# An attention and FFN layer: the first unit's row maximum taken from sums and differences of key pairs, with all keys projected ahead of it

### Which function is being tuned?

```python
def attention(x, Wq, Wk, Wv, Wo):                 # H, KV, D = 8, 2, 64
    qg = x @ Wq
    q, gate = qg[..., :H * D], qg[..., H * D:]
    k, v = x @ Wk, x @ Wv
    q, k = rope(q), rope(k)                       # on the first 16 of 64 dimensions
    scores = einsum('bkgsd,bktd->bkgst', q, k) / sqrt(D)
    out = einsum('bkgst,bktd->bkgsd', softmax(scores), v)
    return (out * silu(gate)) @ Wo

x = layernorm(x + attention(x, ...))              # x: (2, 2048, 256), float32
h = bitlinear(x, w_fc) + gate * (x @ v.T @ fast_b.T @ u.T)
x = layernorm(x + bitlinear(relu(h) ** 2, w_proj))
```

### What was edited?

Unit 0 takes its maximum as the other units do, from sums and differences of key pairs: ScalarE makes 16 absolute values more, and VectorE uses the combined instruction instead of a plain reduction of two banks. For that, k_pair of key head 0 is filled in the front by VectorE (before, GpSimd made its sums and VectorE its differences during the steps of unit 0). All keys are projected, and half of them turned, ahead of the first pass, and the other jobs stand between the passes in a new order. x 3 is rounded by VectorE instead of ScalarE and split by VectorE instead of GpSimd, and the gate weights are split by VectorE instead of GpSimd. GpSimd keeps the splits of keys and queries. The keys' stack of chunk 2 moves from k_pair to qb.

```diff
@@ -87,9 +87,8 @@
-SPLITS = [("wkv",), ("x", 2), ("x", 0), ("wq",), ("x", 3), ("wgate",)]
-SPLITS_ON_VECTOR = 4
-ROUNDED_ON_SCALAR = [("wkv",), ("x", 3), ("x", 0), ("wq",), ("wgate",)]
+SPLITS = [("wkv",), ("x", 2), ("x", 3), ("x", 0), ("wq",), ("wgate",)]
+ROUNDED_ON_SCALAR = [("wkv",), ("x", 0), ("wq",), ("wgate",)]
 SPLIT_FROM = 2
...
@@ -108,18 +107,16 @@
...
-    between = [[("kv", 2, 1)], turned_keys(0, 1) + [("kv", 3, 0)],
-               turned_keys(1, 0) + [("kv", 3, 1)], turned_keys(0, 2) + [("q", 1)],
-               turned_keys(1, 1) + [("q", 2)], turned_keys(0, 3) + [("q", 3)],
-               turned_queries(1) + turned_keys(1, 2), [("gate", 0)] + turned_keys(1, 3)]
+    def passes(first):
+        return [("max", 0, first), ("max", 0, first + 1)]
+
     jobs = [("kv", 0, 0), ("q", 0), ("kv", 0, 1), ("kv", 1, 0)] + turned_queries(0) + [("kv", 1, 1)]
-    jobs += turned_keys(0, 0) + [("kv", 2, 0)]
-    for k in range(PASSES // 2):
-        jobs += [("max", 0, 2 * k), ("max", 0, 2 * k + 1)] + between[k]
-
-    jobs += [("qb", 0, hd) for hd in range(2)]
-    for k in range(1, UNITS):
-        jobs += [("gate", k)] + [("max", 1, j) for j in range(LEAD * (k - 1) // (UNITS - 1), LEAD * k // (UNITS - 1))]
+    jobs += turned_keys(0, 0) + kv(2) + turned_keys(0, 1) + kv(3) + turned_keys(1, 0) + turned_keys(1, 1)
+    jobs += passes(0) + [("q", 1)] + passes(2) + turned_keys(0, 2) + turned_keys(1, 2)
+    jobs += passes(4) + [("q", 2)] + passes(6) + turned_keys(0, 3) + turned_keys(1, 3) + [("gate", 0)]
+    jobs += passes(8) + [("gate", 1)] + passes(10) + [("q", 3)] + passes(12) + turned_queries(1)
+    jobs += passes(14) + [("gate", 2)] + [("max", 1, j) for j in range(LEAD // 2)]
+    jobs += [("qb", 0, hd) for hd in range(2)] + [("gate", 3)] + [("max", 1, j) for j in range(LEAD // 2, LEAD)]
     return jobs
...
@@ -537,33 +529,21 @@
...
-                if u == 0 and j % TILES == 0:
-                    pe.wait_ge(front_copied, count_to(("ka", 0, j // TILES)))
-                if u == 1 and j == 0:
-                    pe.wait_ge(front_copied, count_to(("qa", 1, 1)))
+                if u < 2 and j == 0:
+                    pe.wait_ge(front_copied, count_to(("qa", u, 1)))
                 if u >= 2 and j == 0:
                     pe.wait_ge(late_copied, 2 * (u - 1))
-                if u == 1 and j % (PASSES // 2) == 0:
-                    pe.wait_ge(sums_made, 1 + j // (PASSES // 2))
-                    pe.wait_ge(differences_made, 1 + j // (PASSES // 2))
-                if u == 2 and j % (PASSES // 2) == 0:
-                    pe.wait_ge(late_sums_made, 1 + j // (PASSES // 2))
-                    pe.wait_ge(differences_made, 3 + j // (PASSES // 2))
+                if u < 2 and j % (PASSES // 2) == 0:
+                    pe.wait_ge(sums_made, 2 * u + 1 + j // (PASSES // 2))
+                    pe.wait_ge(differences_made, 2 * u + 1 + j // (PASSES // 2))
                 bank, kv = max_pair(u, j), u % KVH
-                if u == 0:
-                    queries = slice(j % TILES * P, (j % TILES + 1) * P)
-                    keys = slice(j // TILES * CHUNK, (j // TILES + 1) * CHUNK)
-                    for hd in range(2):
-                        mm = nc.tensor.matmul(pairs[:, bank, hd, :], qa[:, u, hd, queries], ka[:, kv, keys],
-                                              start=True, stop=True)
-                else:
-                    tile, hd = j % (PASSES // 2) // 2, j % 2
-                    queries = slice(tile * P, (tile + 1) * P)
-                    keys = slice(j // (PASSES // 2) * CHUNK, (j // (PASSES // 2) + 1) * CHUNK)
-                    nc.tensor.matmul(pairs[:, bank, 0, :], qa[0:D, u, hd, queries], k_pair[0:D, kv, keys],
-                                     start=True, stop=True)
-                    mm = nc.tensor.matmul(pairs[:, bank, 1, :], qa[D:P, u, hd, queries], k_pair[D:P, kv, keys],
-                                          start=True, stop=True)
+                tile, hd = j % (PASSES // 2) // 2, j % 2
+                queries = slice(tile * P, (tile + 1) * P)
+                keys = slice(j // (PASSES // 2) * CHUNK, (j // (PASSES // 2) + 1) * CHUNK)
+                nc.tensor.matmul(pairs[:, bank, 0, :], qa[0:D, u, hd, queries], k_pair[0:D, kv, keys],
+                                 start=True, stop=True)
+                mm = nc.tensor.matmul(pairs[:, bank, 1, :], qa[D:P, u, hd, queries], k_pair[D:P, kv, keys],
+                                      start=True, stop=True)
                 mm.then_inc(max_ready, 1)
...
@@ -935,7 +915,7 @@
...
                 act.wait_ge(max_ready, n + 1)
-                if n >= PASSES + 2:
+                if n >= 2:
                     act.wait_ge(maxed, n - 1)
...
@@ -1075,15 +1055,15 @@
...
             rounds = {("kv", 0, 1): [lambda: round_q(0)], ("kv", 1, 0): [lambda: round_k(0)],
-                      ("ka", 0, 0): [lambda: round_part(("x", 3))], ("kv", 2, 0): [lambda: round_k(1)],
-                      ("kv", 2, 1): [lambda: round_part(("x", 0))], ("ka", 0, 1): [lambda: round_part(("wq",))],
-                      ("ka", 1, 0): [lambda: round_k(2)], ("ka", 0, 2): [lambda: round_part(("wgate",)), lambda: round_k(3)],
-                      ("ka", 1, 1): [lambda: round_q(1)],
-                      ("ka", 1, 2): [lambda: round_q(2)], ("gate", 1): [lambda: round_q(3)]}
+                      ("ka", 0, 0): [lambda: round_part(("x", 0))], ("kv", 2, 0): [lambda: round_k(1)],
+                      ("ka", 0, 1): [lambda: round_part(("wq",))], ("kv", 3, 0): [lambda: round_k(2)],
+                      ("ka", 1, 1): [lambda: round_part(("wgate",))], ("q", 1): [lambda: round_k(3)],
+                      ("gate", 0): [lambda: round_q(1)], ("q", 3): [lambda: round_q(2)],
+                      ("gate", 3): [lambda: round_q(3)]}
             for job in FRONT:
...
                     front_copy(job)
-                elif job[1] >= 1:
+                else:
                     absolute(job[1], job[2])
...
@@ -1222,11 +1197,6 @@
...
-            def add_pairs(half):
-
-                even, odd = tile_pairs(0, half)
-                nc.gpsimd.tensor_tensor(pair_place(slice(0, D), 0, half), even, odd, ALU.add).then_inc(late_sums_made, 1)
-
             def bound_gate(u):
...
@@ -1280,7 +1250,6 @@
...
             split_q(0)
-            split_part(("x", 3))
             split_k(1)
...
@@ -1288,12 +1257,10 @@
...
             split_q(1)
-            split_part(("wgate",))
             for u in range(2, UNITS):
...
             chores = {(0, 1): lambda: copy_late_keys(0), (0, 2): lambda: copy_late_keys(1),
-                      (0, 4): lambda: add_pairs(0), (0, 5): lambda: add_pairs(1),
                       (1, 2): lambda: bound_silu(), (2, 2): lambda: silu_products(), (2, 6): lambda: silu_inverse(),
...
@@ -1368,15 +1335,19 @@
...
-            def add_pairs(half):
-
-                dve.wait_ge(front_copied, count_to(("ka", 1, 2 + half)))
-                even, odd = tile_pairs(1, half)
-                nc.vector.tensor_tensor(pair_place(slice(0, D), 1, half), even, odd, ALU.add).then_inc(sums_made, 1)
+            def pair_keys_wait(g, half):
+
+                dve.wait_ge(front_copied, count_to(("ka", g, 3 if g else 2 * half + 1)))
+
+            def add_pairs(g, half):
+
+                pair_keys_wait(g, half)
+                even, odd = tile_pairs(g, half)
+                nc.vector.tensor_tensor(pair_place(slice(0, D), g, half), even, odd, ALU.add).then_inc(sums_made, 1)
...
-                dve.wait_ge(front_copied, count_to(("ka", g, 2 * half + 1)))
+                pair_keys_wait(g, half)
                 even, odd = tile_pairs(g, half)
...
@@ -1469,27 +1440,19 @@
...
                 banks = pairs[:, max_pair(u, j), :, :]
-                if u == 0:
-                    column = j % TILES * KEYCH + j // TILES
-                    dve.wait_ge(max_ready, n + 1)
-                    nc.vector.tensor_reduce(maxp[:, 0, column:column + PASSES + 1:PASSES], banks, AX_X, ALU.max)\
-                      .then_inc(maxed, 1)
-                else:
-
-                    tile, hd = j % (PASSES // 2) // 2, j % 2
-                    column = (hd * TILES + tile) * 2 + j // (PASSES // 2)
-                    dve.wait_ge(abs_done, n + 1 - PASSES)
-                    nc.vector.tensor_tensor_reduce(out=absd[:, n % 2, :], in0=banks[:, 0, :], in1=absd[:, n % 2, :],
-                                                   scale=0.5, scalar=LOWEST, op0=ALU.add, op1=ALU.max,
-                                                   accum_out=maxp[:, u % 2, column:column + 1]).then_inc(maxed, 1)
+                tile, hd = j % (PASSES // 2) // 2, j % 2
+                column = (hd * TILES + tile) * 2 + j // (PASSES // 2)
+                dve.wait_ge(abs_done, n + 1)
+                nc.vector.tensor_tensor_reduce(out=absd[:, n % 2, :], in0=banks[:, 0, :], in1=absd[:, n % 2, :],
```

(56 more changed lines are left out.)

### What did one profiled run look like?

The page is one execution under the profiler, slowest core; times in us unless marked ns, Lnnn a source line. Parts: engine busy times, 40 slices in busy tenths (PEclk is TensorE's granted clock), DMA queues, the critical chain, the costliest instruction groups (busy, mean ns, idle before and its releaser), DMA issues.

```text
span 244.5 us, 3628 instructions; the slowest of 8 cores (241.2 to 244.5 us)
## 1 busy us (share of the span) xinstructions
PE 229.6 (94%) x1224; PEld 144.6 (59%) x1224; DVE 184.0 (75%) x302; ACT 157.5 (64%) x283; POOL 149.1 (61%) x129
## 2 busy tenths in 40 slices
PE   8896979998999999999999999999999999999990
PEld 8665968875544554454455444555466646399980
DVE  1239888945879666899989987886857489668585
ACT  0474655768776888688867796767577266375240
POOL 6036367753686754679984759998666986333220
PEclk9997999999999999999999999999999999999998
DMA  6892000016000000002000020000200000000001
GB/s 168 181 263 88 0 0 3 1 27 183 0 0 1 0 3 1 0 0 88 0 0 1 0 90 0 0 0 3 86 0 3 0 0 3 0 4 0 0 25 64
DMA packets 6083, 7.86 MB, mean 32 GB/s; under 512 B 704, under 2 KB 4432, under 8 KB 6064
## 3 DMA queue, kind: packets, MB, share of 16 engines
q1 hardware_dynamic: 5392, 7.03, 10.1%
q10 hardware_dynamic: 672, 0.59, 1.2%
HBM read 7.10 MB, written 0.52 MB: 31 GB/s over the span
## 4 chain that ended last, share of the span: by engine, by line
PE 71%; DVE 17%; DMA 5%; issue 2%; ACT 2%; SPq 1%; POOL 0%; ACTq 0%; DVEq 0%
PE ob L606 22%; PE pairs L593 14%; PE pairs L594 11%; DMA xT_sb<-in_xT 5%; PE pairs L563 5%; DVE maxp L1475 5%; PE pairs L444 3%; PE pairs L729 2%; PE pairs L557 2%; PE pairs L744 2%; DVE sums_probs L1510 2%; PE side L700 1%; PE side L616 1%; DVE qa L1592 1%; DVE absd L1482 1%
## 5 line engine op out<-in xcount | busy, mean ns | idle before, releaser
L967 ACT ACTIVATE sums_probs<-pairs 128x512 f32<-128x512 f32 (+1 forms) x96 | 67.6, 739 | 38.6 <-PE pairs L594 37.9
L1217 POOL TENSOR_TENSOR sums_probs<-sums_probs 128x512 f32<-128x512 f32 x52 | 68.2, 1312 | 27.3 <-ACT sums_probs L967 25.9
L1510 DVE TENSOR_REDUCE sums_probs<-sums_probs 128x512 f32<-128x1536 f32 (+1 forms) x32 | 58.8, 1837 | 11.6 <-ACT sums_probs L967 7.8
L606 PE MATMUL ob<-sums_probs,v_sb 128*64 128x512 f32 x256 | 61.8, 604 | 0.0
L593 PE MATMUL pairs<-qa,ka 128*128 128x512 f32 x128 | 54.6, 427 | 0.9 <-DVE maxp L1482 0.6
L594 PE MATMUL pairs<-qb,kb 65*128 65x512 f32 x128 | 50.6, 396 | 0.0
L1482 DVE CUSTOM_DVE_ANT_0 absd<-pairs,absd 128x512 f32<-128x512 f32 x48 | 31.3, 688 | 21.6 <-ACT absd L940 21.5
L593 PEld LDWEIGHTS pairs<-qa,ka 128*128 128x128 f32 x128 | 24.2, 189 | 32.2 <-issue 24.6
L606 PEld LDWEIGHTS ob<-sums_probs,v_sb 128*64 128x64 f32 x256 | 15.6, 136 | 27.3 <-issue 23.3
L594 PEld LDWEIGHTS pairs<-qb,kb 65*128 65x128 f32 x128 | 24.3, 190 | 4.0
L940 ACT ACTIVATE absd<-pairs 128x512 f32<-128x512 f32 x48 | 26.2, 601 | 0.0
(11 more groups left out here) (224 smaller groups left out, 403.9 us busy)
## 6 DMA issues: line engine op xcount, KB each, us to landing
xT_sb<-in_xT SPq DMA_DIRECT2D x3, 512.0 KB, 11.9
w_nat<-in_w_fc SPq DMA_DIRECT2D x2, 512.0 KB, 4.3
w_nat<-in_w_proj SPq DMA_DIRECT2D x2, 512.0 KB, 3.3
xT_sb<-in_xT SPq DMA_DIRECT2D x2, 256.0 KB, 6.4
wqg_sb<-in_wq SPq DMA_DIRECT2D x2, 256.0 KB, 8.4
wqg_sb<-in_wq SPq DMA_DIRECT2D x1, 512.0 KB, 10.7
wo_sb<-in_wo SPq DMA_DIRECT2D x1, 512.0 KB, 11.1
xT_sb<-in_x SPq DMA_DIRECT2D x2, 256.0 KB, 3.4
```

Source lines behind the costliest of these rows:

```text
L606: mm = nc.tensor.matmul(ob[hd * D:(hd + 1) * D, :], v_sb[:, t, kv * D:(kv + 1) * D], probs(n)[:, hd * CHUNK:(hd + 1) * CHUNK], start=(t == ...
L967: nc.scalar.activation(probs(n)[:, i * width * CHUNK:(i + 1) * width * CHUNK], source, ACT.Exp, scale=float(D) ** -0.5).then_inc(probs_rea ...
L1217: nc.gpsimd.tensor_tensor(total, total, part, ALU.add).then_inc(sum_a, 1)
L1510: nc.vector.tensor_reduce(sums_probs[:, SUM_SLOTS[k % 2], CHUNK:2 * CHUNK], parts, AX_X, ALU.add).then_inc(sum_b, 2)
```

### What were the times without the change?

| | us |
|---|---|
| median of 3 runs | 249.65 (247.89 to 259.7) |
| the profiled execution's own time | 246.3 |
| its span (slowest core) | 244.5 (cores: 241.2 to 244.5) |
| busy in the span: TensorE | 229.6 (94%) |
| VectorE | 184.0 (75%) |
| ScalarE | 157.5 (64%) |
| GpSimd | 149.1 (61%) |

### What was expected?

The start of the scores was taken as the bound, with ScalarE pacing the passes before it: scores 1 to 3.5 us later, 249.65 + 2.3 less about 0.6, forecast 251.3 us, range 247.5 to 255.

### What happened to the run time?

Run time went up by 2.4%.

| | before | after |
|---|---|---|
| median of 5 executions, us | 249.65 (245.55 to 259.74) | 252.96 (251.05 to 266.58) |
| ratio, 95% interval | | 1.0244 (1.0185 to 1.0303) |
| the profiled execution's own time, us | 246.3 | 251.05 |
| spans of its cores, us | 241.2 to 244.5 | 247.1 to 249.3 |

The ratio leaves out executions in which a whole die ran slower, which the medians include; so it is not the quotient of the medians.

The account below looks back on a forecast made before the run.

Parts of the forecast that it names:

- The place: Between about 20 and 55 us, before the first score products; relief of VectorE and GpSimd from 60 us on gives nothing back.
- ScalarE would pace the passes: First unit: ScalarE, in order and nearly full with sixteen absolute values (9.7 us), paces sixteen passes, ending at 50 to 52.5 us.
- the sum of the front: Up to the scores: passes end at 50 to 52.5 us, about 6 us follow, scores begin at 56 to 58.5 us.
- the rest follows unchanged: Behind the start of the scores nothing changes, so their later start passes to the total as 2.3 us.
- The start of before: Scores of the kernel before begin at 54.86 us, 7.9 us after the first unit's last reduction at 46.98 us.
- Another 0.6 us: Whole kernel: about 0.6 us subtracted from 249.65 + 2.3, as the lowest time before is 247.89.
- The pace of a pass: First unit: sixteen passes at some 1.1 to 1.25 us each, the first reduced at about 32.5 us instead of 24.
- the tail behind the last reduction: From last reduction to scores: second head's sum and difference, four passes, low queries, fewer gate projections; about 6 us instead of 7.9.
- the strongest way to be wrong: TensorE idles about 2 us at a time, its granted clock falls from 1.00, time 256 us; slower by over 2%: 0.13.
- the lock step: Two-bank ring, ScalarE's copies and the wait for the second half's sums lock together; TensorE idles about 2 us at a time.

### Why was the prediction wrong?

The forecast was 251.3 us, that is 1.65 us or 0.7% more than before, with no change beyond 2% as the likely outcome. The kernel came out 2.4% slower (ratio 1.0244, 1.0185 to 1.0303). The measured median, 252.96 us, does lie within the stated 247.5 to 255 us, but that is luck: the sum started from a median of 249.65 us, and the profiled execution of the same kernel took 246.3. From there it would have given 248.0 us, and the changed kernel's took 251.05. The place was right: everything from the first product with v to the end takes 182.6 us, as before, so the work taken from VectorE and GpSimd there gave nothing back, and all of the loss lies in the front.

**The main cause.** The passes of the first unit start 10 us later (15.85 us behind the start of x 2's rounding, 5.8 before) and are not fast enough to make that up: from first to last they take 20.6 us, 23.1 before. Two parts of the change share in it, in about equal halves. With the new order of jobs and the moved splits kept but plain reductions put back, the ratio was 1.0147 (1.0086 to 1.0208). By the ratios that leaves about 1.5 points to the new order and 1 to the pair form. By the path from the start of x 2's rounding to the first product with v (43.9 us before, 46.7 in that run, 49.95 with the pair form) it is 2.8 us to 3.25. The new order puts all key projections ahead of the passes; in it even plain reductions start at 12.8 us. The pair form then adds 3.0 us to the start and takes nothing off the length (20.15 us plain, 20.6 in pairs), though VectorE's instruction is 688 ns instead of 1216. Each pass now also passes through ScalarE's queue: between the first pass and the last VectorE stood idle for 7.6 us, against 2.1 us before and 0.5 us with plain reductions in the new order (medians of the cores). The order's share is by exclusion, since it was not run without the moved splits; but with x 3 rounded and split, and the gate weights split, where they were before, the ratio rose to 1.038 (1.0308 to 1.0453), so this move does not cost but saves.

**ScalarE's share.** That ScalarE would pace the passes was predicted, and it holds in part. With the absolute values of the first unit cut to 64 of 512 columns the ratio was 1.015 (1.0088 to 1.0213), and the path to the first product with v shortened by 1.6 of the 6 us, with 3.4 us of half clock instead of 6.8 (median) in it. For the rest of the pair form's cost the traces point to order in the queues: waits for the pair keys (2.4 us of TensorE's time on one core) and for absolute values that stand behind copies and roundings. No run prices these one by one. Moving four passes ahead of some key projections brought the first reduction 2.5 us forward and the first product with v 1.65 us; the ratio, 1.0195 (1.0135 to 1.0255), is not clearly better.

**The step that failed: the sum of the front.** It said that scores begin 1 to 3.5 us later, that the rest follows unchanged, and took 0.6 us off. The profiled spans grew by 5.6 us (median of the cores). These terms were off.
- "The rest follows unchanged" put the tail behind the first score product at nothing. From there to the first product with v there were 7.2 us, and now 8.45: 1.25 us. ScalarE rounds the last unit's queries (1.05 us) ahead of the last two absolute values, which the third score product waits for. With that rounding moved one gate earlier, the stretch fell to 7.5 us; in the measured time no gain showed (ratio 1.0253, 1.019 to 1.0316). The diff shows this move and the prediction did not price it.
- The start of before was read from the slowest core alone: 54.86 us, and the median of the eight is 53.45. That core had 3.4 us of half clock behind the start of x 2's rounding, as only one other had, so it was no measure of the others. Scores begin at 57.75 us, 4.3 us later by the medians. Slowest core against slowest core they begin 3.2 to 3.3 us later, inside the stated 1 to 3.5. Reading that core alone hid 1.4 us.
- Another 0.6 us was taken off because the lowest time before was below the median. That lowers the starting point of both kernels and not the change between them.
- The pace of a pass was put at 1.1 to 1.25 us and measured 1.29 (20.6 us for 16, 1.8 us above the middle of the estimate). The first reduction came 0.9 us earlier than forecast (31.6 us against 32.5) and the tail behind the last reduction was 0.9 us shorter (5.1 against 6). So the errors cancel, and that the scores' start lies within the forecast 56 to 58.5 us is partly luck: 0.5 us above its middle is left.

With the forecast change of 1.65 us these four come to 5.4 us, of 5.6 measured.

**The clock.** The prediction held TensorE's clock constant and named its fall only as the strongest way to be wrong. The fall came, the lock step only in part (on a core one idle time of about 2.2 us, then some of 0.8 to 1.4). Before, four of eight cores had one stretch of 3.4 us at 1.2 GHz before 66 us, two of them ahead of x 2's rounding, and four had none; after, every core had 3.4 to 10.2 us (median 6.8). On four cores the fall follows a 2.2 us idle time of TensorE behind the first two passes, and on one of them the same product takes 0.72 to 0.79 us instead of 0.39. What a stretch costs was not isolated. With plain reductions in the new order the four cores with 3.4 us of half clock took 46.9 to 48.7 us from x 2's start to the first product with v (mean 47.6), the four without 46.3 to 46.5 (mean 46.4), so about 1.2 us each; for 5 us more of it that makes an estimate of 1.8 us. But with four passes moved ahead two cores without any took 48.1 and 48.3 us, and three with 6.8 us took 48.1, 48.3 and 50.3. How much of the 6 us the clock adds stays open. The Trainium skill, "TensorE: Matmul & The Clock Gate" (What's actually happening), says that the gate follows how busy the array has recently been, with 1.2 GHz the default; the trace agrees, with 1.00 granted from 20 to 31 us and 0.79 from 31 to 47 us, behind the wait.

**A delay that could not be removed alone.** VectorE's splits slow GpSimd's rotation of one key block from 1.55 to 4.3 us. The Trainium skill, "SBUF — State Buffer" (SBUF: two separate sides), has VectorE and GpSimd exclude each other on a shared port pair when VectorE reads two inputs from SBUF and GpSimd's instruction reads SBUF too; the trace agrees, one of these instructions taking 1.44 us beside a split and 0.45 without. With one of the splits moved behind the pair keys the rotation took 1.55 us again and the first reduction came 1.2 us earlier, yet the first product with v came only 0.2 us earlier, and the ratio was 1.0295 (1.0221 to 1.0369). In that run TensorE waited 1.5 to 1.7 us for the split of the query weights, which now ended later, and the passes took 1.2 us longer. So the gain was paid back at once, and what the slowed rotation alone costs stays open.

### What carries over to other kernels?

A cheaper instruction on a busy engine helps only as far as the chain of one item is not lengthened: here a pass lost 0.45 us on VectorE, gained a 0.6 us stop in another engine's in-order queue, and with two bank pairs to hide it in the sixteen of them took as long as the plain ones in the same order. Before a reordering that delays a paced series by 10 us, ask at what rate it must then run to break even (here, with the work behind the last pass 2.7 us shorter, 16 passes in 15.8 us, 1 us each), and whether every engine in the chain has that rate free. Take milestones from all cores as medians, counted from the landing of the data they need, not from the slowest core alone, and price every instruction that the diff moves in an in-order queue, behind the passes as well as among them.

### What did the runs show of the hardware?

- A stretch of 3.4 us at half clock went with 1.2 us more of path on average in one run (0.5 to 2.3 us on four cores) and with none that shows in another. That TensorE was not the limit throughout would explain this, but was not tested.
- The same sum of 64x512 key pairs took 1130 ns on average before (two of them), which the prediction took as its price, and 677 ns after (four). The two before are 1.58 and 0.67 us on core 7: the long one ran beside a product of GpSimd, on all eight cores (1.58 to 1.62 us), the short one in GpSimd's idle time. Before, core 7, from the timelines of GpSimd and VectorE:

```profile
46.86 1.29 POOL L1193 TENSOR_TENSOR q_low<-sums_probs,q_twice 128x512 fp32r<-128x512 f32 x1 [1.16 <-ACT q_twice L919]
47.11 1.58 DVE L1375 TENSOR_TENSOR k_pair<-ka 64x512 fp32r<-64x512 f32 x1
...
61.53 0.67 DVE L1375 TENSOR_TENSOR k_pair<-ka 64x512 fp32r<-64x512 f32 x1
```

- The rounding of x 2, which waits for its transfer, started 3 us apart on the cores of one execution (14.3 to 17.4 us before) and up to 21.3 us in another.
